# A gated cross-attention block on one core: five orders of work in place of one

**Trace summary.** The page is one execution under the profiler, slowest core; times in us unless marked ns, Lnnn a source line. Parts: engine busy times, 40 slices in busy tenths (PEclk is TensorE's granted clock), DMA queues, the critical chain, the costliest instruction groups (busy, mean ns, idle before and its releaser), DMA issues.

```text
span 1121.2 us, 23652 instructions
## 1 busy us (share of the span) xinstructions
PE 1035.9 (92%) x8372; PEld 616.9 (55%) x8372; DVE 796.0 (71%) x1620; ACT 858.1 (77%) x1445; POOL 772.0 (69%) x739
## 2 busy tenths in 40 slices
PE   2769999999999999999999999999999999999765
PEld 1336556555565655556565555556565555655422
DVE  4586786877868687777868767777868768676544
ACT  3788777786969868796978868796977869596724
POOL 3199977768685777768686686768676687767730
PEclk9889999999999999999999999999999999999777
DMA  7666887687796987787786998788686978768822
GB/s 235 243 178 130 197 165 144 137 170 134 160 164 123 178 171 138 141 169 140 164 157 125 173 165 150 133 169 157 142 175 118 170 140 164 129 137 144 145 52 66
DMA packets 480004, 170.76 MB, mean 152 GB/s; under 512 B 458256, under 2 KB 460048, under 8 KB 479504
## 3 DMA queue, kind: packets, MB, share of 16 engines
q1 hardware_dynamic: 479888, 169.25, 75.6%
HBM read 48.09 MB, written 7.34 MB: 49 GB/s over the span
## 4 chain that ended last, share of the span: by engine, by line
PE 70%; ACT 9%; DMA 8%; POOL 5%; issue 4%; DVE 3%; SPq 1%; ACTq 0%; DVEq 0%; POOLq 0%
PE ps_g L551 37%; PE ps_s L581 9%; PE ps_g L604 8%; PE ps_g L648 8%; PE ps_g L640 6%; DMA hqt<-hq 4%; PE ps_g L592 2%; DMA pt<-p 2%; POOL p L991 2%; ACT hq L938 2%; ACT prob L873 1%; ACT hq L951 1%; ACT L873 1%; ACT h_sb L944 1%; DMA xt<-xh 1%
## 5 line engine op out<-in xcount | busy, mean ns | idle before, releaser
L991 POOL TENSOR_TENSOR p<-prob,p 112x750 f16<-112x750 f32 x256 | 404.4, 1585 | 99.0 <-ACT p L880 93.0
L708 DVE CUSTOM_DVE_ANT_0 prob<-ps_s,mbias 112x750 f32<-112x750 f32 x256 | 232.9, 932 | 90.7 <-PE ps_s L581 87.1
L873 ACT ACTIVATE prob<-prob,rmin 112x750 f32<-112x750 f32 x256 | 233.2, 912 | 24.0 <-DVE rmin L708 23.7
L551 PE MATMUL ps_g<-ctx,wk 128*128 128x375 f16 x1152 | 208.8, 328 | 23.6 <-POOL ctx L1002 21.6
L551 PE MATMUL ps_g<-wv,ctx 128*128 128x512 f16 (+1 forms) x864 | 201.8, 382 | 1.6 <-POOL ctx L1002 1.6
L551 PEld LDWEIGHTS ps_g<-ctx,wk 128*128 128x128 f16 x1152 | 110.9, 99 | 107.8 <-issue 31.4
L581 PE MATMUL ps_s<-k_sb,q_sb 64*112 64x375 f16 x1536 | 151.7, 331 | 17.3 <-DVE rmin L708 17.3
L551 PEld LDWEIGHTS ps_g<-wv,ctx 128*128 128x128 f16 (+1 forms) x864 | 86.9, 103 | 94.6 <-issue 11.4
L880 ACT ACTIVATE p<-prob 112x750 f16<-112x750 f32 x160 | 129.5, 818 | 3.1 <-DMA pt<-p 2.7
L604 PE MATMUL ps_g<-pt,v_sb 128*64 128x224 f16 x2304 | 126.1, 265 | 6.1 <-DMA pt<-p 6.1
L581 PEld LDWEIGHTS ps_s<-k_sb,q_sb 64*112 64x112 f16 x1536 | 90.6, 127 | 72.6 <-issue 37.1
(11 more groups left out here) (130 smaller groups left out, 1477.9 us busy)
## 6 DMA issues: line engine op xcount, KB each, us to landing
ctx_f<-in_ctx SPq DMA_DIRECT2D x47, 375.0 KB, 4.0
xa<-in_x SPq DMA_DIRECT2D x16, 448.0 KB, 4.5
xr<-in_x SPq DMA_DIRECT2D x28, 256.0 KB, 3.5
out<-xr SPq DMA_DIRECT2D x28, 256.0 KB, 2.2
pt<-p SPq DMA_TRANSPOSE x256, 3.9
h_sb<-in_w SPq DMA_DIRECT2D x4, 512.0 KB, 4.3
xr<-in_w SPq DMA_DIRECT2D x4, 512.0 KB, 5.3
pt<-in_w SPq DMA_DIRECT2D x3, 512.0 KB, 8.7
```

The lines of the kernel that those rows point to most:

```text
L551: mm = nc.tensor.matmul(out, lhs, rhs, start=(m == 0), stop=(m == len(steps) - 1))
L708: nc.vector.tensor_tensor_reduce(prob[:, (b * NU + n) % PROBS, :].rearrange("p (c k) -> p c k", c=2), ps_s[0:HT, n % 2, :, 0:CH], mbias[:, ...
L873: nc.scalar.activation(prob[:, (b * NU + n) % PROBS, :], prob[:, (b * NU + n) % PROBS, :], ACT.Exp, bias=rmin[:, n:n + 1], scale=-1.0, acc ...
L991: nc.gpsimd.tensor_tensor(p16[:, u % HILO, 1, 0:J], prob[:, (b * NU + n) % PROBS, :], p16[:, u % HILO, 0, 0:J], ALU.subtract).then_inc(s[" ...
```

**Old kernel.**

| what | before |
|---|---|
| median of 3 executions, us | 1119.56 (1117.58 to 1121.87) |
| span of the profiled execution, us | 1121.2 |
| TensorE (PE) busy, us | 1035.9 (92%) |
| VectorE (DVE) busy, us | 796.0 (71%) |
| ScalarE (ACT) busy, us | 858.1 (77%) |
| GpSimd (POOL) busy, us | 772.0 (69%) |
| 16 DMA engines, mean rate | 152 GB/s |
| share of PE in the chain that ended last | 70% |

**Reference program.**

```python
x = x + tanh(g_xattn[0]) * attention(layernorm(x), ctx_768, mask)   # x 16x224x512, ctx 16x750x384
x = x + tanh(g_ffn[0]) * ffn(layernorm(x))

def attention(x, context, mask):      # 8 heads of 64
    q, k, v = x @ W_q, context @ W_k, context @ W_v
    sim = einsum('bihd,bjhd->bhij', q, k) * 64 ** -0.5
    attn = softmax(where(mask, sim, -max), axis=-1)
    return einsum('bhij,bjhd->bihd', attn, v) @ W_o + b_o

def bitlinear(x, w, b):               # activations to 8 bits, weights to three values
    return act_quant(rmsnorm(x)) @ weight_quant(w).T + b

ffn = lambda x: bitlinear(gelu(bitlinear(x, w1, b1)), w2, b2)       # 512 -> 2048 -> 512
```

**Change tried.** The common list is gone. Each of the five engines (SP issues the DMAs) has a start, a cycle and an end of its own; the cycle is again run fourteen times, and the items and the instructions in them are the same. An engine's list names only items in which it has a part. The turns of the PSUM ring now go by TensorE's list.

```diff
-SEQ = START + [(kind, n, i + stage(kind, n)) for i in range(FIRST, LAST) for slot in SLOTS for kind, n in slot
-               if exists(kind, n, i + stage(kind, n))] + END
+def sequence(engine):
+    start, cycle, end = ORDERS[engine]
+    return start + [(kind, n, i + later) for i in range(FIRST, LAST) for kind, n, later in cycle
+                    if exists(kind, n, i + later)] + end
...
-TURNS = [item for item in SEQ if item[0] in EMPTIED]
+TURNS = [item for item in PE_SEQ if item[0] in EMPTIED]
...
-            bodies(emit)
+            for kind, n, b in PE_SEQ:
+                emit(kind, n, b)
```

The first entries of the common start before, and of SP and ScalarE after:

```diff
-    N1:0:0 LC:0:0 LM:0:0 LX:0:0 CX:0:0 PW:0:0 PD:0:0 XN:0:0 XH:0:0 CX:1:0 XH:1:0 MB:0:0 CX:2:0 PW:1:0 KL:0:0 KL:1:0
...
+    "SP": in_order("""
+    LX:0:0 LC:0:0 LC:1:0 LC:2:0 PD:0:0 PD:1:0 PD:2:0 LM:0:0 LX:0:1 XT:0:0 XT:1:0 WL:1:0 WL:0:0 WL:2:0 WL:3:0
...
+    "ACT": in_order("""
+    CX:0:0 CX:1:0 CX:2:0 XH:0:0 XH:1:0 PW:0:0 PW:1:0 PW:2:0 K:0:0 K:1:0 K:2:0 K:3:0 K:4:0 Q:0:0 Q:1:0 WA:0:0
```

TensorE's cycle. Before, its items in the order of the slots were PV3 Q3 S3 O0 O1 Q0 K0 V0 V1 K1 S4 PV0 F1:0 F1:1 K2 F1:2 F1:3 K3 S5 V2 Q1 V3 S6 PV1 K4 F1:4 to F1:7 S7 K5 V4 F2:0 K6 S0 PV2 S1 V5 K7 S2 Q2 F2:1. After:

```diff
+    PV:3:-1 S:3:0 Q:3:0 O:0:-1 O:1:-1 K:0:1 K:1:1 V:0:1 V:1:1 Q:0:1 S:4:0 PV:0:0 S:5:0 F1:0:-1 F1:1:-1 F1:2:-1
+    F1:3:-1 Q:1:1 K:2:1 K:3:1 V:2:1 V:3:1 S:6:0 PV:1:0 K:4:1 F1:4:-1 F1:5:-1 F1:6:-1 F1:7:-1 S:7:0 K:5:1 K:6:1
+    F2:0:-1 V:4:1 V:5:1 S:0:1 PV:2:0 S:1:1 K:7:1 Q:2:1 S:2:1 F2:1:-1
```

More of the change, by code:

```diff
@@ L71, in tile_of @@
     return (b + 1) * TQ // ROWS - 2 + n
[L74 to L88, removed]
@@ L90 @@
-STAGE_OF_ITEM = {
[4 rows of a table removed]
-}
-def stage(kind, n):
-    return STAGE_OF_ITEM[kind, n] if (kind, n) in STAGE_OF_ITEM else STAGE[kind]
-SLOTS = [
[27 rows of a table removed]
-]
-START = listed("""
-    N1:0:0 LC:0:0 LM:0:0 LX:0:0 CX:0:0 PW:0:0 PD:0:0 XN:0:0 XH:0:0 CX:1:0 XH:1:0 MB:0:0 CX:2:0 PW:1:0 KL:0:0 KL:1:0
[L135 to L170, removed]
@@ L171, with in_order @@
-""", NB)
-SEQ = START + [(kind, n, i + stage(kind, n)) for i in range(FIRST, LAST) for slot in SLOTS for kind, n in slot
-               if exists(kind, n, i + stage(kind, n))] + END
+def in_order(start, cycle, end):
+    return [[(kind, int(n), int(b)) for kind, n, b in (token.split(":") for token in text.split())]
+            for text in (start, cycle, end)]
+FIRST, LAST = 1, 15
+ORDERS = {
+    "SP": in_order("""
+    LX:0:0 LC:0:0 LC:1:0 LC:2:0 PD:0:0 PD:1:0 PD:2:0 LM:0:0 LX:0:1 XT:0:0 XT:1:0 WL:1:0 WL:0:0 WL:2:0 WL:3:0
+    WL:8:0 WL:4:0 WL:5:0 WL:6:0 WL:7:0 WL:9:0 PD:3:0 LX:0:2 LC:0:1 LC:1:1 WL:13:0 WL:14:0 XT:0:1 LC:2:1 XT:1:1
+    T:0:0 T:1:0 T:2:0 T:3:0 WL:12:0 WL:10:0 WL:11:0 WL:15:0 BD:0:0 LM:0:1 T:4:0 T:5:0 T:6:0 T:7:0 T:8:0 T:9:0
+    T:10:0 T:11:0 T:12:0 T:13:0 LC:0:2 LC:1:2 BD:1:0 T:14:0 T:15:0 T:0:1 LC:2:2 LR:1:0
+    """, """
+    LM:0:1 XT:0:1 LX:0:2 T:1:0 XT:1:1 LC:0:2 T:2:0 T:3:0 XQ:0:-1 LR:0:0 T:4:0 T:5:0 T:6:0 LR:1:0 T:7:0 T:8:0
+    XQ:1:-1 LC:1:2 T:9:0 HT:0:-1 T:10:0 T:11:0 T:12:0 HT:1:-1 T:13:0 T:14:0 T:15:0 T:0:1 LC:2:2 F2:0:-1 F2:1:-1
+    """, """
+    T:1:15 LR:0:15 T:2:15 T:3:15 T:4:15 T:5:15 LR:1:15 XQ:0:14 T:6:15 T:7:15 T:8:15 T:9:15 T:10:15 T:11:15
+    XQ:1:14 HT:0:14 T:12:15 T:13:15 T:14:15 T:15:15 XQ:0:15 XQ:1:15 HT:1:14 HT:0:15 HT:1:15 F2:0:14 F2:1:14
+    F2:0:15 F2:1:15
+    """),
+    "PE": in_order("""
+    K:0:0 K:1:0 K:2:0 K:3:0 K:4:0 Q:0:0 Q:1:0 S:0:0 V:0:0 S:1:0 V:1:0 V:2:0 V:3:0 S:2:0 K:5:0 K:6:0 K:7:0 WM:0:0
+    V:4:0 V:5:0 Q:2:0 S:3:0 Q:3:0 Q:0:1 PV:0:0 V:0:1 S:4:0 K:0:1 K:1:1 K:2:1 S:5:0 WM:1:0 V:1:1 V:2:1 S:6:0
+    Q:1:1 PV:1:0 S:7:0 Q:2:1 K:3:1 S:0:1 K:4:1 K:5:1 K:6:1 K:7:1 PV:2:0 S:1:1 V:3:1 V:4:1 V:5:1 S:2:1
+    """, """
+    PV:3:-1 S:3:0 Q:3:0 O:0:-1 O:1:-1 K:0:1 K:1:1 V:0:1 V:1:1 Q:0:1 S:4:0 PV:0:0 S:5:0 F1:0:-1 F1:1:-1 F1:2:-1
+    F1:3:-1 Q:1:1 K:2:1 K:3:1 V:2:1 V:3:1 S:6:0 PV:1:0 K:4:1 F1:4:-1 F1:5:-1 F1:6:-1 F1:7:-1 S:7:0 K:5:1 K:6:1
+    F2:0:-1 V:4:1 V:5:1 S:0:1 PV:2:0 S:1:1 K:7:1 Q:2:1 S:2:1 F2:1:-1
+    """, """
+    PV:3:14 S:3:15 Q:3:15 O:0:14 O:1:14 S:4:15 PV:0:15 S:5:15 F1:0:14 F1:1:14 F1:2:14 F1:3:14 PV:1:15 S:6:15
+    S:7:15 F1:4:14 F1:5:14 PV:2:15 F1:6:14 F1:7:14 F2:0:14 PV:3:15 O:0:15 O:1:15 F1:0:15 F1:1:15 F1:2:15 F1:3:15
+    F1:4:15 F1:5:15 F1:6:15 F1:7:15 F2:1:14 F2:0:15 F2:1:15
+    """),
+    "ACT": in_order("""
+    CX:0:0 CX:1:0 CX:2:0 XH:0:0 XH:1:0 PW:0:0 PW:1:0 PW:2:0 K:0:0 K:1:0 K:2:0 K:3:0 K:4:0 Q:0:0 Q:1:0 WA:0:0
+    XH:0:1 XH:1:1 E:0:0 E:1:0 V:0:0 WA:1:0 WA:2:0 WA:3:0 WA:4:0 WA:5:0 V:1:0 V:2:0 H:0:0 V:3:0 WA:6:0 WA:7:0
+    K:5:0 K:6:0 K:7:0 H:1:0 E:2:0 WR:0:0 E:3:0 WR:1:0 WR:2:0 V:4:0 WA:8:0 WR:3:0 WR:4:0 CX:0:1 CX:1:1 WR:5:0
+    WR:6:0 V:5:0 H:3:0 E:4:0 Q:2:0 PW:3:0 E:5:0 E:6:0 CX:2:1 Q:3:0 Q:0:1 H:4:0 E:7:0 H:6:0 WR:7:0 PV:0:0 WA:9:0
+    V:0:1 PL:0:0 WA:10:0 WA:11:0 K:0:1 WA:12:0 WA:13:0 WA:14:0 WA:15:0 K:1:1 K:2:1 WG:0:0 E:8:0 E:9:0 H:8:0
+    H:9:0 WR:8:0 V:1:1 V:2:1 E:10:0 E:11:0 E:12:0 Q:1:1 WR:9:0 WR:10:0 PV:1:0 Q:2:1 H:11:0 H:12:0 E:13:0 E:14:0
+    E:15:0 PL:1:0 K:3:1 K:4:1 H:14:0 E:0:1 K:5:1 WR:11:0 K:6:1 K:7:1 XH:0:2 XH:1:2 PV:2:0 WR:12:0 H:0:1 WR:13:0
+    E:1:1 WR:14:0 V:3:1 V:4:1 PL:2:0 CX:0:2 H:1:1 E:2:1 V:5:1 WR:15:0
+    """, """
+    CX:1:1 PV:3:-1 PL:3:-1 CX:2:1 E:3:0 E:4:0 Q:3:0 E:5:0 E:6:0 H:3:0 H:4:0 L4:0:-1 K:0:1 K:1:1 V:0:1 V:1:1
+    H:6:0 E:7:0 E:8:0 Q:0:1 PV:0:0 E:9:0 E:10:0 H:8:0 L4:1:-1 H:9:0 GE:0:-1 Q:1:1 PL:0:0 K:2:1 K:3:1 GS:0:-1
+    E:11:0 V:2:1 V:3:1 XH:0:2 E:12:0 PV:1:0 K:4:1 G3:0:-1 PL:1:0 E:13:0 H:11:0 H:12:0 GE:1:-1 K:5:1 GS:1:-1
+    K:6:1 E:14:0 G3:1:-1 H:14:0 V:4:1 E:15:0 E:0:1 V:5:1 PV:2:0 H:0:1 CX:0:2 E:1:1 XH:1:2 H:1:1 PL:2:0 Q:2:1
+    K:7:1 E:2:1
+    """, """
+    E:3:15 E:4:15 E:5:15 H:3:15 H:4:15 PV:3:14 PL:3:14 E:6:15 E:7:15 Q:3:15 H:6:15 L4:0:14 PV:0:15 E:8:15 E:9:15
+    PL:0:15 E:10:15 E:11:15 H:8:15 H:9:15 H:11:15 GE:0:14 GS:0:14 L4:1:14 E:12:15 E:13:15 H:12:15 G3:0:14
+    E:14:15 E:15:15 H:14:15 PV:1:15 PL:1:15 PV:2:15 PL:2:15 GE:1:14 PV:3:15 PL:3:15 GS:1:14 L4:0:15 L4:1:15
+    G3:1:14 GE:0:15 GS:0:15 GE:1:15 G3:0:15 GS:1:15 G3:1:15
+    """),
+    "DVE": in_order("""
+    N1:0:0 XN:0:0 XH:0:0 XH:1:0 PW:0:0 PW:1:0 PW:2:0 KL:0:0 KL:1:0 N1:0:1 KL:2:0 KL:3:0 KL:4:0 QL:0:0 XN:0:1
+    M:0:0 M:1:0 M:2:0 QL:1:0 XH:0:1 XH:1:1 VL:0:0 M:3:0 M:4:0 VL:1:0 VL:2:0 VL:3:0 M:5:0 WM:0:0 KL:5:0 KL:6:0
+    KL:7:0 WQ:0:0 WQ:1:0 WQ:2:0 N1:0:2 WQ:3:0 WQ:4:0 WQ:5:0 XN:0:2 VL:4:0 R:0:0 VL:5:0 M:6:0 QL:2:0 PW:3:0 M:7:0
+    PA:0:0 QL:3:0 QL:0:1 M:8:0 M:9:0 R:1:0 KL:0:1 WQ:6:0 WQ:7:0 VL:0:1 WM:1:0 KL:1:1 M:10:0 KL:2:1 M:11:0 M:12:0
+    WQ:8:0 M:13:0 VL:1:1 R:2:0 VL:2:1 M:14:0 M:15:0 QL:1:1 QL:2:1 PA:1:0 WQ:9:0 WQ:10:0 M:0:1 KL:3:1 KL:4:1
+    WG:0:0 M:1:1 KL:5:1 KL:6:1 KL:7:1 WQ:11:0 PA:2:0 M:2:1 WQ:12:0 WQ:13:0 XH:0:2 M:3:1 R:3:0 VL:3:1 VL:4:1
+    M:4:1 M:5:1 VL:5:1 PA:3:0 XH:1:2 WQ:14:0 WQ:15:0
+    """, """
+    M:6:0 QL:3:0 O:0:-1 L2:0:-1 L3:0:-1 O:1:-1 L2:1:-1 M:7:0 KL:0:1 KL:1:1 VL:0:1 VL:1:1 R:0:0 M:8:0 M:9:0
+    L3:1:-1 QL:0:1 M:10:0 PA:0:0 F1:0:-1 F1:1:-1 F1:2:-1 F1:3:-1 M:11:0 N1:0:2 R:1:0 XN:0:2 QL:1:1 GM:0:-1
+    KL:2:1 KL:3:1 M:12:0 M:13:0 VL:2:1 VL:3:1 G2:0:-1 PA:1:0 KL:4:1 F1:4:-1 F1:5:-1 F1:6:-1 F1:7:-1 M:14:0
+    M:15:0 GM:1:-1 R:2:0 KL:5:1 KL:6:1 G2:1:-1 M:0:1 M:1:1 F2:0:-1 VL:4:1 M:2:1 M:3:1 VL:5:1 PA:2:0 R:3:0 XH:0:2
+    M:4:1 M:5:1 QL:2:1 F2:1:-1 KL:7:1 PA:3:0 XH:1:2
+    """, """
+    R:0:15 M:6:15 M:7:15 QL:3:15 O:0:14 L2:0:14 L3:0:14 M:8:15 M:9:15 O:1:14 PA:0:15 R:1:15 M:10:15 M:11:15
+    F1:0:14 F1:1:14 F1:2:14 F1:3:14 L2:1:14 R:2:15 L3:1:14 M:12:15 M:13:15 GM:0:14 G2:0:14 M:14:15 M:15:15
+    F1:4:14 F1:5:14 PA:1:15 F1:6:14 F1:7:14 PA:2:15 R:3:15 PA:3:15 GM:1:14 F2:0:14 O:0:15 L2:0:15 L3:0:15 O:1:15
+    L2:1:15 L3:1:15 G2:1:14 F1:0:15 F1:1:15 F1:2:15 F1:3:15 F1:4:15 F1:5:15 F1:6:15 F1:7:15 GM:0:15 G2:0:15
+    GM:1:15 F2:1:14 G2:1:15 F2:0:15 F2:1:15
+    """),
+    "POOL": in_order("""
+    N1:0:0 CX:0:0 CX:1:0 CX:2:0 MB:0:0 N1:0:1 L:0:0 WB:0:0 WB:1:0 WB:2:0 WB:3:0 WB:4:0 WB:5:0 WB:6:0 CX:0:1
+    H:2:0 L:1:0 L:2:0 L:3:0 WB:7:0 CX:1:1 CX:2:1 H:5:0 H:7:0 L:4:0 L:5:0 L:6:0 L:7:0 PL:0:0 N1:0:2 WB:8:0 WB:9:0
+    WB:10:0 L:8:0 L:9:0 H:10:0 L:10:0 WB:11:0 WB:12:0 MB:0:1 L:11:0 H:13:0 L:12:0 L:13:0 PL:1:0 WB:13:0 WB:14:0
+    H:15:0 L:14:0 L:15:0 L:0:1 WB:15:0 CX:0:2 PL:2:0 L:1:1
+    """, """
+    CX:1:1 PL:3:-1 H:2:0 CX:2:1 XB:1:-1 L2:0:-1 L:2:0 L:3:0 L:4:0 L2:1:-1 H:5:0 H:7:0 L:5:0 L:6:0 XB:0:0 L:7:0
+    N1:0:2 L3:0:-1 L:8:0 PL:0:0 H:10:0 G2:0:-1 L:9:0 L:10:0 L3:1:-1 L:11:0 L:12:0 MB:0:1 H:13:0 G2:1:-1 PL:1:0
+    L:13:0 L:14:0 H:15:0 L:15:0 L:0:1 CX:0:2 L:1:1 PL:2:0
+    """, """
+    H:2:15 L:2:15 XB:1:14 L:3:15 PL:3:14 H:5:15 L:4:15 L:5:15 L2:0:14 H:7:15 L:6:15 L:7:15 XB:0:15 XB:1:15
+    H:10:15 L:8:15 L:9:15 L2:1:14 L:10:15 L:11:15 L3:0:14 G2:0:14 PL:0:15 H:13:15 L:12:15 L:13:15 H:15:15
+    L:14:15 L:15:15 PL:1:15 PL:2:15 PL:3:15 L2:0:15 L2:1:15 G2:1:14 L3:1:14 L3:0:15 G2:0:15 G2:1:15 L3:1:15
+    """),
+}
@@ L178 @@
+def sequence(engine):
+    start, cycle, end = ORDERS[engine]
+    return start + [(kind, n, i + later) for i in range(FIRST, LAST) for kind, n, later in cycle
+                    if exists(kind, n, i + later)] + end
```

(17 more changed lines are left out.)

**After the run.** The edit saved 2.3% of the run time.

| what | before | after |
|---|---|---|
| median of 4 executions, us | 1120.39 (1117.58 to 1121.87) | 1094.50 (1094.12 to 1096.21) |
| ratio to before, 95% interval | | 0.9769 (0.9744 to 0.9794) |
| span of the profiled execution, us | 1121.2 | 1092.3 |
| PE busy, us | 1035.9 (92%) | 1025.8 (94%) |
| DVE, ACT, POOL busy, us | 796.0, 858.1, 772.0 | 793.5, 856.0, 768.4 |

The account below looks back on a forecast made before the run. The prediction took TensorE to bound the long middle, with the larger idle time at the ends. Its terms 3 + 3 + 2 + 2 + 1 = 11 us led from 1119.56 to about 1109 us, range 1096 to 1121 us.

Parts of the forecast that it names:

- PE bounds the middle: Long middle: TensorE busy 441.38 and 440.69 of 448 us at full clock, its waits there 13.9 us of 896.
- most of the idle time is at the two ends: Both ends: TensorE idle 40.7 us in the first 112 us and 30.7 us in the last 113.2 us.
- The step that failed: From idle time at the ends to gains: about 3 us and perhaps 2 us at the start, perhaps 2 at the end.
- The opening, taken as 3 us: Before the first product: context loaded and rounded ahead of wk, overlapping the load of wk, about 3 us earlier.
- The rest of the start, taken as 2 us: First 112 us, after the first product: weight quantising spread over engines anew, worth perhaps 2 us of 13.5 idle.
- The end, taken as 2 us: Last 113.2 us: GpSimd's list regrouped around the last L items, perhaps 2 us; last tile's chain stays serial.
- The middle, taken as 3 us: Fourteen cycles: K0 K1 V0 V1 in a row and S5 behind PV0 win back about 3 of 13.9 us.
- The feared case: Middle: a new order makes TensorE wait 1 us more per cycle, ends win nothing, about 1134 us; slower by over 0.5%: 0.12.
- The clock, taken as 1 us: Both ends: less idle time keeps the granted clock, 0.94, 0.88 and 0.78 there, higher, worth 1 us.

**Why the forecast had the direction right and the size wrong.**

The forecast was 1109 us, 11 us less than before; measured were 1094.5 us, 25.9 us less and below the range that was given.

**The main cause.** The new orders shorten PE's waits, above all at the beginning: of 28.9 us between the profiled executions 18.8 us are idle time of PE, 10.2 of them up to the last product with V of the first batch. The other 10.1 us are PE's busy time for the same instructions, a part of it by the clock. With the new starts alone and the rest as before the kernel took 1108.0 us against 1120.5, 12.5 us or about half of the gain; with the new ends alone 1113.4 us (7.1 us less), with the new cycles alone 1116.2 us (4.3 us less). Their ratios add up to 0.979 against 0.977 for the whole change.

**Where the time lies.** That PE bounds the middle and that most of the idle time is at the two ends was right: PE was idle for 40.7 us of the first 112 and 30.7 us of the last 113, against 13.9 us of the 896 between. The step that failed is the one from idle time to what can be won. The forecast took 3 us at the opening, 2 us in the rest of the start, 2 us at the end, 3 in the middle and 1 by the clock, about a tenth of the idle time at the ends, with no row behind most of these sizes. For the rest of the start and for the end it did not ask what each wait stood behind.

**The opening, taken as 3 us.** The mechanism was right: context ahead of the weights. The first product began at 15.9 us in place of 21.1, and the kernel with nothing but this opening took 1114.4 us against 1120.6, a ratio of 0.9949, 5.7 us. The forecast saw that ScalarE took wk ahead of the context (of its three pieces, the first had been rounded before), but not that the same order held up GpSimd: ScalarE rounded the second and third pieces at 15.5 and 16.9 us, GpSimd did the mask between them, and the third was ready there only at 21.0 us. With the new opening the last operand is the rest of wk on VectorE, at 15.9 us.

**The rest of the start, taken as 2 us.** Together with the end this is the term that missed most: the start without the opening is worth about 12.5 - 5.7 = 7 us. In the profiled executions it was 8.3 us up to the last product with V of the first batch, 4.1 us of it less idle time and 4.2 us less busy time for the same instructions, with a mean granted clock of 0.94 in place of 0.90. PE's scores had waited 12.3 us on row minima of VectorE, 8.9 us in one piece, where between the two minima of one pair of scores VectorE's part of the list held two pieces of quantised weights (one of 2.7 us), the statistics and centring of batch 2 and two evictions; after the change the waits on minima were 1.9 us in all. The wait on the sum of the weights fell from 4.1 to 1.1 us. Most of that was given back in a new wait of 10.4 us on an eviction of V, which now stands in VectorE's list behind the pieces of quantised weights and the centring of batch 2. No kernel moved the minima alone, so what they are worth by themselves is not shown: in the kernel before PE waited again up to 77.8 us, for 1.6 us, for a context piece of GpSimd that stood behind weight work there, and an earlier minimum alone might only have made this wait longer. The chain of waits of the kernel before held the needed lines: a score product at 60.6 us, the chain's next at 81.4, and between them a weight piece of 2.65 us on VectorE, and two weight and two context pieces on GpSimd.

**The end, taken as 2 us.** The new end alone gave 7.1 us. In the profiled executions the last stretch was 9.5 us shorter after the change, of which by comparison with five executions of the old end at several clocks some 4 to 6 us belong to the order. The 7.1 us hold clock as well: against executions of the kernel before at a like clock it is 4 to 5 us. GpSimd's residual additions were moved from between the last pieces of the probabilities, as had been expected, and PE's second product with V was put ahead of the last two scores; which of these counts for how much was not measured.

**The middle, taken as 3 us.** The new cycle alone gave 4.3 us, and 3.9 us over thirteen batches in the trace. With start and end new as well the same thirteen batches took 4.6 us less. This term was nearly right. The feared case, a new wait of 1 us in every cycle, did not come.

**The clock, taken as 1 us.** The direction was right and the size too small. PE stood at 1.2 GHz for 59.2 us before and for 44.9 us after; at some 0.3 us for each us, the slope of the last stretch, that is about 4 us, an estimate. They are a part of what the start and the end won and do not come on top.

**The freedom of each engine.** Whether it was needed was not asked in the forecast. The opening does not need it, as its new lists are still parts of one common list. For the rest of the start it counts: with three items moved by at most three places, so that the five starts are again parts of one list, the kernel took 1115.1 us and not 1108.0, and at a like clock some 4 us more. That this is one near common list and not the best one leaves open what a new search under one common list would have brought.

**What to carry to other kernels.**

Where one engine is busy for 98% of the middle, look for the gain of a reordering in its waits at the two ends, and price it wait by wait: each with who releases it, what stands in that engine's queue ahead of the release without being needed yet, and which wait comes next when this one is gone. A preparation that is not urgent (here the quantising of the weights) can be dear in the queue of an engine whose small results the bounding engine waits for: ahead of a row minimum it stood in a wait of 8.9 us, and moved ahead of an eviction it stands in one of 10.4 us. Undo such a change by stretches of time: starts, cycles and ends can be exchanged singly, and their gains added up here.

**What was not expected of the hardware.**

The length of the last stretch depended on the clock as much as on the order. With the same instructions and the same order TensorE's clock stood at 1.2 GHz for 20.5 us in one profiled execution and for 38.7 us in another, and the stretch took 95.8 and 101.3 us. The kernels with new starts or cycles spread by 2.5 to 7.3 us over 4 to 6 executions, the kernel after by 2 us over 4. A difference of 3 us between two single profiles of such a kernel is therefore no evidence, unless the clock rows of both are laid beside it.
